# Feed-forward with FP4 rounding: x transposes one step later, and the rounding offset by |x| on ScalarE and a clamp on VectorE

## The edit

The x transposes of a quad on PE, and their copy on ScalarE, move from the odd step in which GpSimd quantises the quad to the even step after it. The offset is made by one ScalarE pass, the absolute value times RND, and a clamp from below at RND_MIN, in place, on DVE just ahead of the move. The intermediate tiles of the square go.

```diff
                 def offset_x(q):
                     n = ffn_quads(p, q)
                     a.wait_ge(s["fx_ratio"], n + 1)
-                    need(a, "fx_offset", n)
-                    act(xsquare[:, :], ps[:, X_BANK, :], ACT.Square, scale=SQ).then_inc(s["fx_square"], 1)
-                    a.wait_ge(s["fx_square"], n + 1)
                     need(a, "fx_grid", n)
-                    act(xoff[:, :], xsquare[:, :], ACT.Identity, bias=lnc[:, 3:4]).then_inc(s["fx_offset"], 1)
+                    act(xoff[:, :], ps[:, X_BANK, :], ACT.Abs, scale=RND).then_inc(s["fx_abs"], 1)
 
                 def offset_h(r):
                     n = ffn_pairs(p, r)
                     a.wait_ge(s["fh_ratio"], n + 1)
-                    need(a, "fh_offset", n)
-                    act(hsquare[:, :].rearrange("p (k n) -> p k n", k=2), up_banks(r), ACT.Square, scale=SQ).then_inc(s["fh_square"], 1)
-                    a.wait_ge(s["fh_square"], n + 1)
                     need(a, "fh_grid", n - 1)
-                    act(hoff[r % 2][:, :], hsquare[:, :], ACT.Identity, bias=lnc[:, 3:4]).then_inc(s["fh_offset"], 1)
+                    act(hoff[r % 2][:, :].rearrange("p (k n) -> p k n", k=2), up_banks(r), ACT.Abs, scale=RND).then_inc(s["fh_abs"], 1)
...
-                    if r % 2 and q < QN:
-                        xT_copy(q)
+                    if r % 2 == 0 and 0 < q <= QN:
+                        xT_copy(q - 1)
...
+                def clamp(name, off, n):
+                    v.wait_ge(s[name + "_abs"], n + 1)
+                    ts(out=off[:, :], in0=off[:, :], scalar1=RND_MIN, scalar2=None, op0=ALU.max).then_inc(s[name + "_offset"], 1)
+
                 def move_x(q):
                     n = ffn_quads(p, q)
+                    clamp("fx", xoff, n)
                     v.wait_ge(s["fx_offset"], n + 1)
...
                 def move_h(r):
                     n = ffn_pairs(p, r)
+                    clamp("fh", hoff[r % 2], n)
                     v.wait_ge(s["fh_offset"], n + 1)
...
                 def h_transposes(r):
                     n = ffn_pairs(p, r)
                     pe.wait_ge(s["fh_quant"], n + 1)
-                    need(pe, "fx_T_copied", ffn_quads(p, min((r + 1 + FILL + 1) // 2, QN)))
+                    need(pe, "fx_T_copied", ffn_quads(p, min((r + 5) // 2, QN)))
...
-                    if r % 2 and q < QN:
-                        x_transposes(q, r)
+                    if r % 2 == 0 and 0 < q <= QN:
+                        x_transposes(q - 1, r)
```

More of the change, by code:

```diff
@@ L152, in build @@
         hoff = [sb("hoff0", [P, 2 * F], BF16), sb("hoff1", [P, 2 * F], BF16)]
-        xsquare, hsquare = sb("xsquare", [P, QD * P], BF16), sb("hsquare", [P, 2 * F], BF16)
         xblk = sb("xblk", [P, 3, QD * P // BLK])
```

## The program it belongs to

```python
def fp4_quant_dequant(x):                      # blocks of 16 along the last dim
    xb = x.reshape(shape[:-1] + (shape[-1] // BLOCK, BLOCK))
    scale = jnp.max(jnp.abs(xb), axis=-1, keepdims=True) / 6.0
    scale = jnp.maximum(scale, jnp.float32(1e-12))
    xn = xb / scale
    idx = jnp.searchsorted(_MID, jnp.abs(xn))  # grid 0, .5, 1, 1.5, 2, 3, 4, 6
    q = _GRID[idx] * jnp.sign(xn) * scale
    return q.reshape(shape)
def fp4_linear(x, w):
    return jnp.einsum('bsk,nk->bsn', fp4_quant_dequant(x), fp4_quant_dequant(w))
# H, I = 128, 352; x is (2, 2048, 128)
h = jax.nn.silu(fp4_linear(x, w_gate)) * fp4_linear(x, w_up)
return fp4_linear(h, w_down)

x = x + attention_a(_layernorm(x))
x = x + ffn(_layernorm(x))
x = x + attention_b(_layernorm(x))
x = x + ffn(_layernorm(x))
```

## Where the time went without the edit

| | |
|---|---|
| time, median of 3 | 938.81 us (938.22 to 940.07) |
| profiled execution | 946.1 us, span 944.4 us |
| PE matmul busy | 647.7 us (69%) |
| DVE busy | 517.8 us (55%) |
| ACT busy | 331.6 us (35%) |
| POOL busy | 315.4 us (33%) |
| chain that ended last | PE 44%, DVE 24%, issue 11%, POOL 11%, ACT 9% |

### One profiled run, no edit

One profiled execution on the slowest core, in us unless ns is written; L12 is line 12 of the kernel. 1 busy time (PEld: TensorE's weight loads), 2 busy tenths in 40 slices (PEclk: granted clock), 3 DMA queues, 4 the chain that ended last, 5 costly groups with the idle time before them and its releaser, 6 DMA issues.

```text
span 944.4 us, 14051 instructions
## 1 busy us (share of the span) xinstructions
PE 647.7 (69%) x5231; PEld 457.9 (48%) x5231; DVE 517.8 (55%) x1030; ACT 331.6 (35%) x571; POOL 315.4 (33%) x408
## 2 busy tenths in 40 slices
PE   2468878886766769546656763898998935666565
PEld 1458856664333349424434452455555623344444
DVE  7435643331895876444566452566666733555543
ACT  2221113333341421145555431333334343545442
POOL 6610000000000003334466665355556333344443
PEclk9568989999797889768888766799999966888878
DMA  9200000000000000000000000000000000000000
GB/s 266 58 1 1 1 0 1 1 0 1 2 0 1 1 0 1 0 1 0 1 1 1 0 1 0 1 1 2 1 2 1 1 1 0 12 11 12 15 20 23
DMA packets 13676, 10.48 MB, mean 11 GB/s; under 512 B 1398, under 2 KB 12598, under 8 KB 13492
## 3 DMA queue, kind: packets, MB, share of 16 engines
q1 hardware_dynamic: 13620, 9.73, 3.7%
HBM read 7.63 MB, written 2.10 MB: 10 GB/s over the span
## 4 chain that ended last, share of the span: by engine, by line
PE 44%; DVE 24%; issue 11%; POOL 11%; ACT 9%; ACTq 0%; DMA 0%; DVEq 0%; POOLq 0%
PE ps L1099 5%; PE ps L1185 4%; PE ps L1319 4%; PE ps L1214 3%; PE ps L1126 3%; POOL arena L272 3%; PE ps L1256 2%; PE ps L1338 2%; DVE ps L878 2%; DVE hblk L882 2%; DVE r L793 2%; ACT hoff L579 2%; PE ps L1235 2%; PE ps L1227 2%; ACT hsquare L576 2%
## 5 line engine op out<-in xcount | busy, mean ns | idle before, releaser
L896 DVE TENSOR_TENSOR arena<-ps,hoff 128x704 f32<-128x704 f32 x32 | 28.5, 892 | 111.7 <-ACT hoff L579 111.7
L1227 PE MATMUL ps<-eye,arena 128*128 128x128 f32 x64 | 17.8, 434 | 92.0 <-POOL arena L265 83.1
L1237 PE MATMUL ps<-wguT,arena 128*128 128x352 f32 x128 | 61.4, 568 | 12.1 <-DVE arena L896 12.0
L1185 PE MATMUL ps<-G,xw 128*126 128x512 f32 x72 | 47.3, 810 | 30.1 <-ACT xw L499 22.4
L327 POOL TENSOR_TENSOR ln<-mv,lnc 128x4 f32<-128x4 f32 x64 | 12.9, 201 | 156.7 <-DVE mv L673 156.7
L1256 PEld LDWEIGHTS ps<-wdT,arena 128*128 128x128 f32 (+1 forms) x384 | 51.6, 211 | 23.9 <-ACT arena L554 22.1
L1256 PE MATMUL ps<-wdT,arena 128*128 128x128 f32 (+1 forms) x384 | 56.7, 303 | 8.7 <-ACT arena L554 8.6
L1235 PE MATMUL ps<-wguT,arena 128*128 128x352 f32 x128 | 61.6, 569 | 1.5 <-ACT arena L541 1.4
L346 POOL MEMSET early<- 128x2560 f32 x2 | 4.5, 2232 | 174.0 <-PE ps L1170 163.6
L375 POOL TENSOR_SCALAR_AFFINE_SELECT arena<-arena 128x1024 f32<-128x1024 f32 x32 | 35.0, 1093 | 77.5 <-ACT arena L630 77.5
L1248 PE MATMUL ps<-eye,arena 128*128 128x128 f32 (+1 forms) x192 | 35.1, 331 | 35.5 <-POOL arena L275 35.5
(11 more groups left out here) (194 smaller groups left out, 1587.8 us busy)
## 6 DMA issues: line engine op xcount, KB each, us to landing
X<-in_x SPq DMA_DIRECT2D x8, 256.0 KB, 4.3
out<-X SPq DMA_DIRECT2D x8, 256.0 KB, 2.3
wqkv<-in_wqkv SPq DMA_DIRECT2D x1, 1024.0 KB
band<-in_band SPq DMA_DIRECT2D x1, 897.8 KB
early<-in_wfc SPq DMA_DIRECT2D x1, 512.0 KB
kI<-in_scaled_eye SPq DMA_DIRECT2D x1, 192.0 KB
wattn<-in_wattn SPq DMA_DIRECT2D x1, 192.0 KB, 7.1
S<-in_wd SPq DMA_DIRECT2D x1, 176.0 KB, 3.5
```

The lines of the kernel that those rows point to most:

```text
L1185: last = mm(ps[0:WI, w, :], xw[:, w * WO:w * WO + WI], G1[:, b, :], start=True, stop=True)
L1227: last = tp(ps[:, T_BANK, k * P:(k + 1) * P], xquant[:, k, :], eye[:, :])
L1237: mm(up_banks(r)[:, t % 2, :], x, wguT[:, F:2 * F], start=True, stop=True).then_inc(s["f_up"], 1)
```

## Forecast, written ahead of the run

No engine is full; a wait chain bounds the feed-forward, with PE reaching the x transposes before GpSimd finishes the quad. 70 us from stalled quads plus perhaps 5 us: 939 - 75 = 864 us, range 848 to 884.

## Measured

New time over old: 0.911, so faster.

The changed kernel takes 855.59 us (median of 4, 854.14 to 856.28) against 938.51 us before: a ratio of 0.911, interval 0.910 to 0.913, or 83 us less. The forecast was 864 us with a range of 848 to 884.

What follows compares the result with a forecast made beforehand.

Steps and rivals of the forecast that it cites:

- The long step shrinks to about the short one: Steps with a stalled x quad: 12.95 us shrinks to about the short step's 7.37, 5.8 us each, 70 us.
- The removed pass and the clamp nearly cancel: Offset of h: losing a 0.88 us ScalarE pass, gaining a DVE clamp (up to 0.89), leaves two steps at 14.5 us.
- perhaps 5 us where the second quad holds up the first pair: Where the second quad of x holds up the first pair of h: perhaps 5 us saved on top of the 70.
- The way to the slower side: Late transposes hold up next gate and up matmuls, clamp costs 0.89 us over 32 pairs: about 945 us; slower: 0.02.

## Review

### Why the prediction was right, and where its terms were off

**The main cause is the x transposes' place in the order of the engines, and it is shown.** With the transposes and their copy one step later, and the offset left as it was, the kernel took 857.3 us; with the whole change 855.6; with the offset changed alone 938.8, against 938.4 to 938.5 before. In the kernel before, PE came to a quad of x (four tiles) before GpSimd had finished it, waited 4.94 us (6.7 in the first stalled step of each call), and ScalarE, DVE and the next steps stood behind it: the step, from one move of h to the next, took 12.95 us. One step later PE finds the quad finished, and that step takes 6.50 us. A second run points at the same wait from the other side: with GpSimd quantising the x quad before the h pair and nothing else changed, the kernel took 903.7 us.

**"The long step shrinks to about the short one": right, and it was a little better.** The prediction took 5.8 us from each of twelve stalled steps, 70 us. Between the first and the last move of h the traces show 141.5 - 105.9 = 35.6 us less in the first call and 142.4 - 103.8 = 38.6 us less in the second, 74 us. Of each 6.45 us in the second call, most is the wait of 4.94 us; the rest includes 0.51 us in the four transposes (1.11 to 0.60 us) and the slow matmuls behind them: PE's granted clock was 0.61 over the 6 us around the stalled transposes, so for most of them at the lower of its two levels (1.2 of 2.4 GHz), after an idle stretch of 5 us, and 1.00 around the same place in the changed kernel. That the wait brought the clock down is likely but not shown, and its length alone does not decide: with one normalisation moved ahead in the kernel before, the transposes took 1.11 us behind eight waits of 3.5 us and 0.66 us behind one of 3.69. The prediction did not count that part apart, as it used a whole step at the faster pace as its measure.

**"The removed pass and the clamp nearly cancel": right in the sum, for reasons that the prediction did not have.** Changing the offset alone moved nothing that can be measured (ratio 0.999, interval 0.996 to 1.002). The clamp was expected between a third and the whole of a 0.89 us pass. By itself it takes 0.33 us (the fastest of 32), and 0.28 us for the x quad; but the one for h took a median of 0.76 us and up to 1.05, which is past the upper bound, since it waits for GpSimd, as shown below. It falls on the engine that limits the kernel once the stall is gone: without the clamps the changed kernel takes 836.5 us, 19 us less. The two passes on ScalarE that it replaces took 1.70 us from the start of the first to the move of h; one pass and the clamp take, counted the same way, 795.12 - 793.25 = 1.87 us at the end of the steps that had no stall and 787.63 - 786.37 = 1.26 us at the end of those that had one (second call), and 2.55 and 1.59 us in most of the first call. Beside the kernel with the transposes moved and the old offset, a pair of steps is thus 0.5 us shorter in the second call (13.99 against 14.47 us) and 1.0 us longer in the first (14.7 against 13.68): what nearly cancels is the sum over the kernel.

**The step that was mis-sized: "perhaps 5 us where the second quad holds up the first pair".** It was 8.5 us in the first call and 7.6 us in the second, 16 us together, by the time from the first ratio of x to the first move of h (25.06 to 16.60 us, and 25.03 to 17.42). The prediction saw that the first pair no longer waits for the second quad's transposes. It missed that ScalarE normalised the second quad only after the first quad's transposes and copy, so that the quad's whole chain began late; moving the copy a step later puts it behind the normalisation. Moving that normalisation ahead in the kernel before took 4 us off each start and left it with 932.6 us against 943.2 on the same chip. Changing the offset alone took 1.3 and 1.5 us off the starts, which the prediction hadn't counted either. If these shares add up, about 5 us of the 16 are left for the wait that the prediction had named, and its 5 us were about right for that wait alone.

**The sum.** 74 + 16 us are 90 us by the two traces, while the medians are 83 us apart. The profiled execution of the kernel before took 946.1 us, 7.6 us above its median, and the executions of that kernel in all runs lay between 935.6 and 946.2. Two sources of such a spread are seen. In the run with one normalisation moved ahead, one of the twelve stalled steps took 11.91 us instead of 12.95, and in it the transposes ran in 0.66 us instead of 1.11. And near the end of the calls single steps of 7.74 and 8.25 us stand in the profile of the kernel before, where that other run has 6.34 and 6.61 us: 3 us together. That these make up the 7.6 us wasn't tested. The forecast of 864 us is 8 us too high by the medians: the starts gave 11 us more than was counted, the stalled steps 4 us more by the traces, and part of both is not in the median of before.

**The way to the slower side did not come about.** It had the late transposes hold up the next step and each of 32 clamps cost 0.89 us, and put that at 945 us; by these terms it comes to 939 + 32 x 0.89 = 967 us, so 945 was a wrong sum. In the second call the step that now holds the transposes takes 7.49 us, against 7.37. The room is there: GpSimd was done with a quad at 789.75 us and PE came to it at 790.91. That room is 1.2 us, so an x quantising that is longer by more would bring a wait back.

### What to carry to other kernels

When engines walk through one fixed order, look for the instruction that stands first in line for something finished last; moving it to the next step frees everything queued behind it, as long as its result isn't needed sooner. Here, with the move alone, the step that took the work over kept its 7.38 us in most of the second call. Read the gain from the length of a step with and without the wait, and read the start of the pipeline separately, since an order that binds two stages together delays the first items too. Price an instruction moved to another engine by what it costs on the engine that limits the kernel after the change, and beside the instructions that run at that moment, not by its fastest time.

### What the runs showed of the hardware

The clamp on DVE, bf16 in SBUF to bf16 in SBUF, waits for a GpSimd instruction that is under way. GpSimd's and DVE's timelines of the changed kernel:

```profile
779.51 1.38 POOL L274 TENSOR_TENSOR arena<-arena,hblk 128x704 f32<-128x704 f32 x1
...
780.12 0.97 DVE L862 TENSOR_SCALAR hoff<-hoff 128x704 bf16<-128x704 bf16 x1
...
783.73 0.28 DVE L862 TENSOR_SCALAR xoff<-xoff 128x512 bf16<-128x512 bf16 x1
...
786.01 1.38 POOL L274 TENSOR_TENSOR arena<-arena,hblk 128x704 f32<-128x704 f32 x1
...
787.16 0.43 DVE L862 TENSOR_SCALAR hoff<-hoff 128x704 bf16<-128x704 bf16 x1 [0.82 <-ACT hoff L572]
787.35 1.26 POOL L261 TENSOR_TENSOR arena<-arena,xoff 128x512 f32<-128x512 f32 x1
```

The first GpSimd instruction ends at 780.89 us and the clamp that began beside it at 781.09; the second ends at 787.39 and the clamp at 787.59. Both clamps end 0.20 us after it, though they began 0.77 and 0.23 us before its end. In the first call a clamp that began at 461.33 beside the residual on GpSimd (461.25 to 461.97) ended at 462.17, 0.20 us after it again. Of the 32 clamps of h, 29 began with a GpSimd instruction under way, and 28 of them ended 0.20 us after it; the other one began 0.10 us before its end and took 0.35 us in all. Clamps that began with no GpSimd instruction under way took 0.28 us (512 elements) and 0.33 to 0.34 us (704). The other way round the cost is smaller: the GpSimd subtraction L261 that is issued while the clamp is at work takes 1.26 us instead of 1.15. The move, which reads PSUM and one tile in SBUF, shows nothing of this: it takes 0.89 us before and after (0.890 to 0.893 in all 32).

The Trainium skill has this in "SBUF — State Buffer", section "SBUF: two separate sides": GpSimd and those DVE instructions that use two ports for one tensor, or have two SBUF inputs (these only against a GpSimd instruction that reads SBUF), take a shared pair of ports as an exclusive lock for the whole instruction, and the one that comes later blocks. The trace agrees for the clamps, with 0.97 us for a clamp that takes 0.33 alone. The Trainium skill, page "VectorE: DVE Perf Modes", section "The TRN2 errata — SBUF-src ops pay a fixed extra latency per instruction", has a fixed term of about 150 cycles measured for a bf16 copy at four elements a cycle of 0.96 GHz. By it the clamp of 704 elements is estimated at (150 + 704 / 4) / 0.96 = 340 ns, and the fastest one took 332 ns.
